# Softmax denominators: the last chunk of each sum added by an accumulating DMA, four sums in place of five

## The diff under test

A sum now spans four chunks: a group has four sums in place of five. In all groups but the last, GpSimd adds the first three chunks of a sum (two adds of 128 x 2048) and then starts a DMA from its own queue which adds the fourth chunk into the buffer (accum_op). Totals, and the ring's reuse of such a last chunk, wait on the DMA's semaphores, `joined`, one for each buffer. The places of "t" in STEPS move, the last total of a group comes in the next group's step 3, and VectorE's steps for dividing move back to fit. In the last group all adds remain on GpSimd and VectorE, two sums each.

```diff
-SUM_ENDS = [3, 6, 9, 12, 15]
+SUM_ENDS = [3, 7, 11, 15]
-LAST_ON_DVE = (1, 3, 4)
+LAST_ON_DVE = (1, 3)
-STEPS = ("wwtuusssuusu", "suwuusussuwtu", "suuswuussu", "suwsuussu",
+STEPS = ("wwuusssuusu", "suwuusussuwu", "suuswuussu", "suwtsuussu",
          "swsususu", "suswsusuu", "ssuswuus", "susuwusuus",
-         "suswsusuu", "ssutusuus", "suswsuusu", "ssuwuuss",
-         "suutwsuussu", "suwussusuu", "stussusuu", "swsssT")
+         "suswtsusuu", "ssuusuus", "suswsuusu", "ssutwuuss",
+         "suuwsuussu", "suwussusuu", "sussusuu", "swtsssT")
-TOTAL_LAG = 2
+TOTAL_LAG = 1
-SPREAD_AT, INVERT_AT, DIVIDE_AT, SPLIT_AT = 10, 17, 21, 36
-TAKE_AT, ROUND_AT, NEG_AT = 8, 25, 61
+SPREAD_AT, INVERT_AT, DIVIDE_AT, SPLIT_AT = 22, 24, 26, 35
+TAKE_AT, ROUND_AT, NEG_AT = 8, 27, 61
...
+        joined = [sem(f"joined{b}") for b in range(2)]
...
+            elif c in SUM_ENDS:
+                i = sum_of(c)
+                eng.wait_ge(joined[(g * SUMS + i) % 2], 16 * joins(g, i))
...
+            for g in range(NG - 1):
+                for i, (start, end) in enumerate(zip(SUM_STARTS, SUM_ENDS)):
+                    b = (g * SUMS + i) % 2
+                    at = chunk_sum[:, b, :]
+                    for k in range(start + 1, end + 1):
+                        if k == start + 1:
+                            wait(pool, den_done, g * SUMS + i - 1)
+                        else:
+                            pool.wait_ge(added, g * ADDS + adds_through(k - 1, range(SUMS), 1))
+                        pool.wait_ge(exp_done, HG * (g * KC + k + 1))
+                        if k == end:
+                            nc.gpsimd.dma_start(at, probs[:, k % PRING, :], accum_op=ALU.add).then_inc(joined[b], 16)
+                        else:
+                            nc.gpsimd.tensor_tensor(at, probs[:, start % PRING, :] if k == start + 1 else at,
+                                                    probs[:, k % PRING, :], ALU.add).then_inc(added, 1)
```

More of the change, by code:

```diff
@@ L49 @@
 TURNED = UNITS + 1
-SUM_ENDS = [3, 6, 9, 12, 15]
+SUM_ENDS = [3, 7, 11, 15]
 SUMS = len(SUM_ENDS)
 SUM_STARTS = [0] + [end + 1 for end in SUM_ENDS[:-1]]
-LAST_ON_DVE = (1, 3, 4)
-STEPS = ("wwtuusssuusu", "suwuusussuwtu", "suuswuussu", "suwsuussu",
+LAST_ON_DVE = (1, 3)
+STEPS = ("wwuusssuusu", "suwuusussuwu", "suuswuussu", "suwtsuussu",
          "swsususu", "suswsusuu", "ssuswuus", "susuwusuus",
-         "suswsusuu", "ssutusuus", "suswsuusu", "ssuwuuss",
-         "suutwsuussu", "suwussusuu", "stussusuu", "swsssT")
+         "suswtsusuu", "ssuusuus", "suswsuusu", "ssutwuuss",
+         "suuwsuussu", "suwussusuu", "sussusuu", "swtsssT")
 PV_LAG = 4
-TOTAL_LAG = 2
-LAST_STEPS = ("ssssww", "ssssww", "sssst", "sssstww",
-              "ssssw", "ssssw", "ssssw", "sssstw",
-              "ssssw", "ssssw", "sssswt", "ssssw",
+TOTAL_LAG = 1
+LAST_STEPS = ("ssssww", "ssssww", "ssss", "sssstww",
+              "ssssw", "ssssw", "ssssw", "ssssw",
+              "sssstw", "ssssw", "ssssw", "sssstw",
               "ssssw", "ssssww", "sssswt", "ssssww")
@@ L271, in sum_of, with adds_through, joins @@
             return next(i for i, end in enumerate(SUM_ENDS) if c <= end)
-        def adds_through(c, mine):
-            whole = sum(SUM_ENDS[i] - SUM_STARTS[i] for i in mine if SUM_ENDS[i] < c)
+        def adds_through(c, mine, by_dma=0):
+            whole = sum(SUM_ENDS[i] - SUM_STARTS[i] - by_dma for i in mine if SUM_ENDS[i] < c)
             i = sum_of(c)
-            return whole + (max(c - SUM_STARTS[i], 1) if i in mine else 0)
+            return whole + (max(min(c, SUM_ENDS[i] - by_dma) - SUM_STARTS[i], 1) if i in mine else 0)
         def on_dve(g, i):
             return g == NG - 1 and i in LAST_ON_DVE
-        ADDS = adds_through(KC - 1, range(SUMS))
+        ADDS = adds_through(KC - 1, range(SUMS), 1)
         LAST_ON_POOL = [i for i in range(SUMS) if i not in LAST_ON_DVE]
+        def joins(g, i):
+            return (g * SUMS + i) // 2 + 1
         def wait_added(eng, g, c):
@@ L292, in wait_added @@
                 wait(eng, last_added, adds_through(c, LAST_ON_DVE))
+            elif g == NG - 1:
+                wait(eng, added, g * ADDS + adds_through(c, LAST_ON_POOL))
+            elif c in SUM_ENDS:
+                i = sum_of(c)
+                eng.wait_ge(joined[(g * SUMS + i) % 2], 16 * joins(g, i))
             else:
-                wait(eng, added, g * ADDS + adds_through(c, LAST_ON_POOL if g == NG - 1 else range(SUMS)))
+                wait(eng, added, g * ADDS + adds_through(c, range(SUMS), 1))
         def first_unit(k):
@@ L442, in _ @@
             pool.wait_ge(q_turned, TILES)
[L443 to L447, removed]
+            for g in range(NG - 1):
[13 more added lines that the diff above has]
+                                                    probs[:, k % PRING, :], ALU.add).then_inc(added, 1)
+            for i in range(SUMS):
+                if not on_dve(NG - 1, i):
+                    before = adds_through(SUM_STARTS[i] - 1, LAST_ON_POOL) if i else 0
+                    add_chunks(pool, nc.gpsimd, NG - 1, i, added, (NG - 1) * ADDS + before)
             def slots(j):
```

## The program it belongs to

```python
scores = einsum('bhqd,bkd->bhqk', q, k) * 32 ** -0.5
attn = softmax(scores, axis=-1)
out = einsum('bhqk,bkd->bhqd', attn, v)
```

## Baseline

| what | value |
|---|---|
| median of 3 runs | 1155.54 us (1151.96 to 1155.82) |
| the profiled execution: time, span | 1152.9 us, 1150.9 us |
| TensorE busy (matmul) | 1073.0 us, 93% |
| VectorE busy | 853.6 us, 74% |
| ScalarE busy | 674.3 us, 59% |
| GpSimd busy | 856.1 us, 74% |
| granted TensorE clock, mean | 0.957 |
| from 326 to 382 us (about one group): TensorE, VectorE, ScalarE, GpSimd busy | 53.57, 41.80, 34.82, 48.57 us |
| DMA share in the same stretch | 0.06 |

### Its profile

The page is one execution under the profiler, slowest core; times in us unless marked ns, Lnnn a source line. Parts: engine busy times, 40 slices in busy tenths (PEclk is TensorE's granted clock), DMA queues, the critical chain, the costliest instruction groups (busy, mean ns, idle before and its releaser), DMA issues.

```text
span 1150.9 us, 16196 instructions
## 1 busy us (share of the span) xinstructions
PE 1073.0 (93%) x5728; PEld 589.5 (51%) x5728; DVE 853.6 (74%) x1499; ACT 674.3 (59%) x1257; POOL 856.1 (74%) x246
## 2 busy tenths in 40 slices
PE   6999799999999999999999999999999999888995
PEld 5984354545454545454545454545454545336884
DVE  6989676868686868686868686868686868357875
ACT  5540465657565656565656565656565647674564
POOL 2342397979897979797979798979797979852443
PEclk9995798999999999999999999999999989999999
DMA  4230101010101010101010101010101010016531
GB/s 144 69 115 1 28 1 29 1 29 1 29 1 29 1 29 1 29 1 29 1 29 1 29 1 30 1 29 1 29 1 29 1 29 1 1 43 196 165 128 55
DMA packets 36472, 39.16 MB, mean 34 GB/s; under 512 B 5040, under 2 KB 22064, under 8 KB 36400
## 3 DMA queue, kind: packets, MB, share of 16 engines
q1 hardware_dynamic: 36400, 38.23, 11.5%
HBM read 12.78 MB, written 4.19 MB: 15 GB/s over the span
## 4 chain that ended last, share of the span: by engine, by line
PE 80%; issue 5%; DVE 4%; DMA 4%; SPq 3%; POOL 2%; ACT 1%; POOLq 0%; DVEq 0%; ACTq 0%
PE ps L902 23%; PE ps L843 23%; PE o_ps L911 19%; PE ps L804 8%; PE den_ps L922 5%; DVE max_part L627 3%; DMA q_op<-q_lo 3%; SPq L370 2%; SPq L364 2%; PE ps L794 1%; POOL chunk_sum L318 1%; POOL o_t L463 1%; PE o_ps L794 1%; DMA x_in<-x 0%; DVE max_part L632 0%
## 5 line engine op out<-in xcount | busy, mean ns | idle before, releaser
L632 DVE TENSOR_REDUCE max_part<-ps 128x1 f32<-128x512 f32 x960 | 601.7, 683 | 191.1 <-PE ps L843 190.6
L563 ACT ACTIVATE probs<-ps 128x512 f32<-128x512 f32 x960 | 515.2, 596 | 308.6 <-PE ps L902 300.0
L318 POOL TENSOR_TENSOR chunk_sum<-probs 128x2048 f32<-128x2048 f32 x77 | 352.7, 4580 | 137.5 <-ACT probs L563 117.7
L318 POOL TENSOR_TENSOR chunk_sum<-chunk_sum,probs 128x2048 f32<-128x2048 f32 x93 | 426.2, 4582 | 20.1 <-ACT probs L563 13.8
L843 PE MATMUL ps<-k_op,q_op 96*128 96x512 f32 x960 | 365.5, 424 | 39.9 <-DMA q_op<-q_lo 39.8
L902 PE MATMUL ps<-q_op,k_op 98*128 98x512 f32 x1024 | 376.9, 419 | 3.1 <-DMA q_op<-neg_lo 3.1
L843 PEld LDWEIGHTS ps<-k_op,q_op 96*128 96x128 f32 x960 | 182.0, 196 | 203.0 <-DVE max_part L632 86.7
L911 PE MATMUL o_ps<-probs,v_sb 128*32 128x512 f32 x2048 | 274.4, 615 | 0.7 <-ACT probs L567 0.7
L902 PEld LDWEIGHTS ps<-q_op,k_op 98*128 98x128 f32 x1024 | 197.3, 195 | 142.5 <-ACT probs L563 77.4
L911 PEld LDWEIGHTS o_ps<-probs,v_sb 128*32 128x32 f32 x2048 | 44.3, 109 | 103.4 <-ACT probs L563 54.6
L922 PE MATMUL den_ps<-chunk_sum,ones 128*32 128x512 f32 x640 | 84.5, 600 | 3.2 <-POOL chunk_sum L318 2.8
(11 more groups left out here) (76 smaller groups left out, 734.5 us busy)
## 6 DMA issues: line engine op xcount, KB each, us to landing
q_op<-q_hi SPq DMA_DIRECT2D x128, 64.0 KB, 2.0
x_in<-x SPq DMA_DIRECT2D x16, 256.0 KB, 2.6
q_op<-q_lo SPq DMA_DIRECT2D x64, 64.0 KB, 2.0
att_t<-q_hi SPq DMA_DIRECT2D x16, 256.0 KB, 3.2
att_t<-q_lo SPq DMA_DIRECT2D x16, 256.0 KB, 3.4
xe_in<-x SPq DMA_DIRECT2D x16, 256.0 KB, 2.8
out<-o_t SPq DMA_DIRECT2D x16, 256.0 KB, 2.4
wqkv<-w_qkv_t SPq DMA_DIRECT2D x4, 288.0 KB, 4.7
```

The costliest lines, as they stand in the source:

```text
L318: on.tensor_tensor(at, probs[:, start % PRING, :] if k == start + 1 else at, probs[:, k % PRING, :], ALU.add).then_inc(done, 1)
L563: nc.scalar.activation(probs[:, c % PRING, h * QB:(h + 1) * QB], ps[:, (HG * KC * g + n) % ROOMS, :], ACT.Exp, scale=SCALE).then_inc(exp_d ...
L632: nc.vector.tensor_reduce(max_part[:, k // KB, k % KB:k % KB + 1], unit_room((g - 1) * TURNED + k), AX.X, ALU.max).then_inc(mx_reduced, 1)
```

## Expected

TensorE was taken to set the pace in a head group, matmuls filling 80% of the chain of waits. Savings of 9 to 10 us and about 1 us, less 2 to 3 us for stalls, gave 1148 us, between 1135 and 1172.

## Timing with the edit

Change in run time: +4.8%.

The changed kernel took 1209.93 us (median of 4 runs, 1207.87 to 1212.74) against 1154.49 us for the kernel before on the same chip: a ratio of 1.0485, with a 95% interval of 1.0454 to 1.0515. It is 55 us slower. The profiled execution spans 1210.9 us, 60.0 us more than before.

What follows compares the result with a forecast made beforehand.

Steps and rivals of the forecast that it cites:

- the total in the gap: Total in a group's opening step, at 525.87; the next matmul waits for q_lo until 529.34 anyway, so it was called free.
- none in that gap: 3.5 us: After the change, a group's four totals all stand beside weighted sums, none in the opening wait, costing 3.5 us.
- 0.88 us beside a weighted sum: Time one total adds on TensorE when next to a weighted sum, read from 512.10 to 512.98.
- The sum: Whole kernel: 9 to 10 us saved in 15 groups, about 1 us in the last, less 2 to 3 us for stalls.
- 1.2 us each, alone among scores: Two totals per group before: 1.00 us on TensorE plus an estimated 0.2 us for the broken cadence.
- The waits on the transfer: Totals about 10 us after the last chunk might now and then stall TensorE; 2 to 3 us taken off the saving.
- the bound of 13.6 us: Upper time for the 1 MB accumulating transfer, four times the 256 KB that took 3.4 us.
- The collision with the fill of q: Group boundaries: transfer delays q_lo's fill and two totals by about 2 us in 15 groups, costing 30 us; about 1175 us.
- The last group: The last of 16 groups was to save about 1 us.
- The saving of 0.6 to 0.7 us in each group: Per group, priced totals fall from 4.2 us to 3.5 us, 9 to 10 us in 15 groups.

## Review

### Why the prediction was wrong

The forecast was 1148 us, faster by about 7 us. The kernel became slower by 55 us, at 1209.93 us.

**Main cause.** The new order takes totals out of places where TensorE had to wait anyway. With the accumulating transfers replaced by adds on GpSimd and the new order kept, the kernel still took 1185.88 us, so 32 us of the loss belong to the order, VectorE's steps included, and 24 us to the transfers. The order loses in two ways.

The first is the opening of a group. The total that TensorE did for nothing while it waited for the next group's q is gone, each group computes all its four totals on the path, and the wait leaves TensorE idle for 3.28 us where it was idle for 2.43 us. After the longer idle time the granted clock stays at its lower level (1.2 GHz) for longer. Counted as stretch times (1 - clock), that costs 3.4 us in most groups in place of 1.7 us, 49.8 us against 29.0 us over the 15 groups ahead of the last. One run shows it: with multiplications by zero put into the gap, and the program otherwise as changed, the kernel took 1192.24 us: more work, 18 us less time, and the clock's cost was back at 29.9 us. A second agrees: with one total moved from the end of its group into the gap of the next, and all transfers kept, the kernel took 1171.86 us, so that 38 of the 55 us were gone, though that move also took the total's own time, its wait for a transfer and late fills of q off the path. In the Trainium skill, "TensorE: Matmul & The Clock Gate", section "HAM oscillation — how this bites in real kernels", describes this: a wait for DMA data gets TensorE throttled again, and the work behind the wait starts slowly, once for each such wait. The traces here agree for most openings, with clocks of 0.50 and 0.68 in the two stretches behind one such wait; two of the 15 openings of the kernel before show no lower clock.

The second is inside a group: scores that wait for VectorE's row maxima, some 19 us, told below. In the kernel without the transfers these 19 us, the clock (41.4 us in place of 29.0 us) and 4.0 us more in the last group account for its 32 us.

**The step that failed: the total in the gap was taken as free, and so its removal was priced at nothing (four totals on the path, "none in that gap: 3.5 us").** A total's own time was read rightly, 0.88 us beside a weighted sum, and so was that the total in the gap was free. The error was to treat a free total as one that can go without a loss. Its removal saved nothing, since the fill of q set the end of the wait, still 5.4 us after the turn; and it turned its time into idle time, after which the clock was lower: 20.8 us more in the count. The sum had no term for the clock, although the average of 0.957 stood in the table. Nor had it a term for VectorE, which had used two of the totals that were priced as a full cost (1.2 us each, alone among scores) to catch up.

**The waits on the transfer: 2 to 3 us were taken off.** TensorE's idle time before totals that a transfer released was 10.1 us, of which 7.0 us stand in the last step of a group. The transfer itself was faster than the bound of 13.6 us, 7.1 us in the median, but it starts only behind GpSimd's two adds: in one group it started at 604.49 us and the total was due 6.6 us later. The forecast had counted about 10 us from the chunk to its total.

**The collision with the fill of q, told as the way to the slow side: fill and two totals late by about 2 us in each of 15 groups, 1175 us in all.** The direction was right, the share and the size were not. Three fills of fifteen came late, by 9.5 us together, one of them by 6.1 us. With the transfers replaced by adds on GpSimd in the changed order, no fill came late and the kernel took 1185.88 us: collisions, waits and the clock lost behind them are together worth 24 us. With the transfers in the old order, none at an opening, it took 1160.59 us, 0.48% more than before. The transfers' traffic as such is thereby no cause of the 55 us. Of how transfers share the engines, the Trainium skill, "DMA: Bandwidth & Descriptors", section "Queues, rings and completion order", says that each DMA engine takes the queues in turn, a whole packet at a time; a small fill behind a large transfer then waits for its turns. The trace agrees as far as it goes: of the small fills q_lo landed after 3.4 us in the median, against 2.0 us before.

**The last group: about 1 us was to be saved.** It became 5.7 us longer. GpSimd had three adds for one sum where it had two, and totals waited for 6.3 us in place of 3.2 us, 4.99 us of it for the last of these adds. The rest is open: with the transfers in the old order this stretch was 4.4 us longer too (168.8 us), with waits as before. No row of that group stood in the sum.

**The saving of 0.6 to 0.7 us in each group is not to be seen.** With the total back in the gap, a group pays three totals where the kernel before paid four, and yet groups whose opening cost as much clock (1.7 us) took 58.0 to 58.6 us in eight cases of nine, against 57.6 to 58.1 us before. The trace shows what gave it back: scores that wait for VectorE's row maxima, as here in the changed kernel on TensorE and VectorE, where scores start 0.23 us apart and then one starts after 0.6 us:

```profile
641.31 0.63 PE L928 MATMUL ps<-q_op,k_op 98*128 98x512 f32 x2
642.13 0.50 PE L869 MATMUL ps<-k_op,q_op 96*128 96x512 f32 x1 [0.20 <-DVE max_part L658]
642.47 0.39 PE L928 MATMUL ps<-q_op,k_op 98*128 98x512 f32 x1
...
640.52 0.23 DVE L734 RECIPROCAL rden<-den_t 128x16 f32<-128x16 f32 x1
640.79 0.73 DVE L736 STREAM_TRANSPOSE den_ps<-rden 128x512 f32<-128x512 f32 x1
641.43 1.25 DVE L658 TENSOR_REDUCE max_part<-ps 128x1 f32<-128x512 f32 x2
```

Three scores of a group start 0.5 to 0.6 us after the one ahead of them, and the next one 0.34 us later: 0.4 to 0.5 us lost each time, with VectorE busy without a pause. In the 15 groups ahead of the last there are 44 such places, some 19 us in all. The kernel before has none, nor has the kernel with the transfers in the old order; every kernel with the new order has 44, without the transfers too.

The first of the three is the one shown, amid VectorE's steps for dividing, which stand closer together in the changed kernel. In the first group, which has nothing to divide yet, it is missing. The other two have no such steps. A few scores ahead of them the kernel before has a total alone among scores, which gives VectorE time to catch up; it even idles behind it (TensorE, then VectorE):

```profile
676.57 1.07 PE L922 MATMUL den_ps<-chunk_sum,ones 128*32 128x512 f32 x8
...
678.10 2.48 DVE L632 TENSOR_REDUCE max_part<-ps 128x1 f32<-128x512 f32 x4 [0.34 <-PE ps L843]
```

Without that total VectorE has no idle time there, and TensorE waits for it instead. No run moved these totals or VectorE's steps alone, so these two causes are read from the traces and not shown by an experiment. With the 19 us the parts cover the profiled difference of 60.0 us: 20.8 (clock), 10.1 (waits for transfers), 9.5 (late fills) and 5.7 (last group) make 65 us with them, of which about 4 us are counted twice, as the clock's count includes idle time.

### What to carry to other kernels

Work that fills an unavoidable wait of TensorE is not only free; it may be holding the clock up. Before you remove or move it, read the idle time and the granted clock on both sides of the wait, for a busy engine at half the clock looks just as busy. Ask also which other engine catches up meanwhile: two totals that looked like a full cost had given VectorE its time. And a row in the chain of waits tells what released a step: how long the engine on the path stood still for it is in that engine's own idle time, here 10 us where the chain showed 121.

### What the runs showed of the hardware that was not expected

- 0.85 us more of idle time (3.28 against 2.43 us) doubled what the clock cost at most openings, from 1.7 to 3.4 us. The relation is not strict: without the transfers, gaps of 3.28 us cost 1.7 us in 7 of the 14 groups behind the first and 3.4 us in the others.
- An accumulating transfer of 1 MB from buffer to buffer in the core's memory landed after 7.1 us in the median (6.9 to 9.7). The Trainium skill, "DMA: Bandwidth & Descriptors", section "Anatomy of one DMA — SWDGE (gpsimd) path", gives for a transfer from GpSimd's queue about 2.0 us plus its bytes at 436 GB/s, an estimate of 4.4 us for 1 MB. The measured time of the accumulating one is 1.6 times that.
- While such a transfer ran, SyncE's issues of small fills took longer as well: two fills in 3.06 us (from 429.86) where two took 1.22 us just before.
